# Attention step in a new order: products between transposes, scores and weighted values

## What was changed

The projection moves into the step of the weighted values, so the stage `ST_PROJ` goes away and each later stage comes one step earlier: the first layer's pipeline has 20 steps for 21, the second's 22 for 23. The transposed norm goes to `probT_ps` for `gemm`, and its high and low parts are taken in the norm's own step. TensorE's list is rewoven: the values of the two tiles stand apart, each ahead of one tile's weighted values, and queries and keys run in four pairs between transposes and projection. ScalarE and VectorE get a new order that follows it. The matmuls and their shapes stay the same. The core of the diff (`values`, `queries_keys` and `gate_rows` of ScalarE and `values_norm` of VectorE hold what stood in `body` before):

```diff
-ST_LN1, ST_QK, ST_SCORE, ST_PV, ST_PROJ, ST_LN2, ST_GATE, ST_ROUTE = range(8)
+ST_LN1, ST_QK, ST_SCORE, ST_PV, ST_LN2, ST_GATE, ST_ROUTE = range(7)
...
 # ScalarE
                     def norm_high(s, t):
-                        b = at(s, ST_QK)
+                        b = at(s, ST_LN1)
                         if b is not None:
                             ge(act, qk_mm, NQK * (L + b - 1))
                             act.wait_ge(ln_T, 2 * L + 2 * b + t + 1)
-                            high(hs[b % 2], gemm[t], t, h_hi)
+                            high(hs[b % 2], probT_ps[:, 512 * t:512 * (t + 1)], t, h_hi)
...
-                    def body(s):
-                        attn_high(s, 0)
-                        probs(s, 0)
-                        attn_high(s, 1)
-                        norm_high(s, 0)
-                        probs(s, 1)
-                        norm_high(s, 1)
-                        exps(s, 0)
...
+                    def body(s):
+                        probs(s, 0)
+                        probs(s, 1)
+                        exps(s, 0)
+                        for t in range(2):
+                            values(s, t)
+                        gate_rows(s)
+                        queries_keys(s, range(0, 2))
+                        for t in range(2):
+                            attn_high(s, t)
+                        queries_keys(s, range(2, 4))
+                        for t in range(2):
+                            norm_high(s, t)
                         exps(s, 1)
...
+                        queries_keys(s, range(4, NQK))
...
 # VectorE
                     def body(s):
-                        attn_low(s, 0)
                         softmax_shift(s, 0, 0)
                         softmax_shift(s, 0, 1)
+                        norms = {k: at(s, st) for k, st in enumerate((ST_LN1, ST_LN2)) if at(s, st) is not None}
+                        if norms:
+                            ln_statistics(norms)
+                        values_norm(s, 0)
+                        values_norm(s, 1)
+                        softmax_shift(s, 1, 0)
+                        softmax_shift(s, 1, 1)
+                        if 0 in norms:
+                            ln1(norms[0])
...
+                        attn_low(s, 0)
                         attn_low(s, 1)
                         norm_low(s, 0)
                         norm_low(s, 1)
...
+                        if 1 in norms:
+                            ln2(norms[1])
                         b = at(s, ST_PV)
...
 # TensorE
+                    def free(s, c):
+
+                        b = at(s, ST_LN1)
+                        if b is not None:
+                            pe.wait_ge(h_lo, 4 * L + 4 * b + 2 * c + 2)
+                        b = at(s, ST_GATE)
+                        if l and b is not None:
+                            pe.wait_ge(lg_sb, 2 * b + c + 1)
...
+                    def weighted_values(s, t):
                         b = at(s, ST_PV)
                         if b is not None:
                             i = b % 2
-                            pe.wait_ge(v_sb, 8 * L + 8 * b + 8)
...
+                            pe.wait_ge(v_sb, 8 * L + 8 * b + 4 * t + 4)
+                            pe.wait_ge(pt_sb, 4 * L + 4 * b + 2 * t + 2)
+                            ge(pe, y_gate, 2 * L + 2 * (b - 1) + t + 1)
...
+                    def norm_transposes(s):
+                        b = at(s, ST_LN1)
+                        if b is not None:
+                            for t in range(2):
+                                pe.wait_ge(ln_x, 2 * L + 2 * b + t + 1)
+                                gate = at(s, ST_GATE)
+                                if l and gate is not None:
+                                    pe.wait_ge(lg_sb, 2 * gate + t + 1)
+                                elif at(s, ST_PV) is not None:
+                                    pe.wait_ge(pt_sb, 4 * L + 4 * at(s, ST_PV) + 3 + t)
+                                else:
+                                    free(s - 1, t)
+                                transposes(xh[:, t, :], probT_ps[:, 512 * t:512 * (t + 1)]).then_inc(ln_T, 1)
...
+                    def projection(s):
+                        b = at(s, ST_PV)
+                        if b is not None:
+                            for t in range(2):
+                                ts = slice(t * P, (t + 1) * P)
+                                if b == 0:
+                                    pe.wait_ge(blo_in, 16 * (l + 1))
+                                pe.wait_ge(os_lo, 4 * L + 4 * b + 2 * t + 2)
+                                seven(pe, tbank[t][:, 0:D], lambda s, r: os5[0:r, s, ts],
+                                      lambda s, r: w5[0:r, s, 3 * D:HID], False, PROJ_TAIL).then_inc(pj_mm, 1)
+
+                    def products(s, n0):
+                        b = at(s, ST_QK)
+                        if b is not None:
+                            for n in (n0, n0 + 1):
+                                queries_keys(b, n)
+
+                    def body(s):
+                        prob_transposes(s, 0)
+                        score(s, 0)
+                        values(s, 0)
+                        prob_transposes(s, 1)
+                        weighted_values(s, 0)
+                        values(s, 1)
+                        weighted_values(s, 1)
+                        score(s, 1)
+                        gate_transposes(s)
+                        products(s, 0)
+                        logits(s)
+                        attn_transposes(s)
+                        products(s, 2)
+                        norm_transposes(s)
                         if placed(s) is not None:
                             prefixes(s, placed(s))
...
+                        products(s, 4)
+                        projection(s)
+                        products(s, 6)
```

More of the change, by code:

```diff
@@ L609, in body @@
                                 load_slot_dn(sp, 0, 0)
-                        b = at(s, ST_PROJ)
+                        b = at(s, ST_PV)
                         if b is not None:
@@ L726, in exps, with values, queries_keys, gate_rows @@
                             act.activation(prob[t][:, :, :], prob[t][:, :, :], ACT.Exp, scale=float(HD) ** -0.5).then_inc(s_exp, 1)
-                    def body(s):
-                        attn_high(s, 0)
-                        probs(s, 0)
-                        attn_high(s, 1)
-                        norm_high(s, 0)
-                        probs(s, 1)
-                        norm_high(s, 1)
-                        exps(s, 0)
+                    def values(s, t):
+                        b = at(s, ST_QK)
+                        if b is not None:
+                            i = b % 2
+                            ge(act, pv_mm, 2 * L + 2 * (b - 2) + t + 1)
+                            act.wait_ge(v_mm, 2 * L + 2 * b + t + 1)
+                            vals = gemm[t][:, 0:D].rearrange("p (h o d) -> p h o d", o=2, d=HD)
+                            for half in range(2):
+                                for odd in range(2):
+                                    act.activation(
+                                        vbd[i][odd * SEQ:(odd + 1) * SEQ, 2 * t + half, :, odd * VW:odd * VW + HD],
+                                        vals[half * SEQ:(half + 1) * SEQ, :, odd, :], ACT.Copy).then_inc(v_sb, 1)
+                    def queries_keys(s, ns):
+                        b = at(s, ST_QK)
+                        if b is not None:
+                            for n in ns:
+                                q, g = QK_ITEMS[n]
+                                col = q * (HEADS // HG) + g
+                                act.wait_ge(qk_mm, NQK * (L + b) + n + 1)
+                                act.activation(qkT[q][:, g, :], gemm[n % 2][:, 0:BLK], ACT.Identity,
+                                               bias=bqk[l][:, col:col + 1]).then_inc(qk_sb, 1)
+                    def gate_rows(s):
                         b = at(s, ST_GATE)
@@ L743, in body @@
                                 act.activation(hT[t][0:TAIL, 2, :], bank[0:TAIL, 2 * P:3 * P], ACT.Copy).then_inc(ht_sb, 1)
[L744 to L755, removed]
-                        exps(s, 1)
[L757 to L762, removed]
+                    def body(s):
[11 more added lines that the diff above has]
+                            norm_high(s, t)
+                        exps(s, 1)
+                        queries_keys(s, range(4, NQK))
                     def next_weights():
@@ L766, in next_weights @@
                             split_w1_hi(act, 1, c)
-                    steps(body, {} if l else {NB + ST_PROJ - 1: next_weights})
+                    steps(body, {} if l else {NB + ST_PV - 1: next_weights})
                 @block.vector
@@ L803, in norm_low @@
                     def norm_low(s, t):
-                        b = at(s, ST_QK)
+                        b = at(s, ST_LN1)
                         if b is not None:
```

(107 more changed lines are left out.)

## The computation

```python
ada = silu(t_emb) @ w_ada + b_ada
shift_a, scale_a, gate_a, shift_f, scale_f, gate_f = split(ada, 6, axis=-1)
h = layernorm(x) * (1 + scale_a) + shift_a
q, k, v = split_heads(h @ w_qkv + b_qkv)
attn = softmax(einsum('bhnd,bhmd->bhnm', q, k) * HD ** (-0.5))
o = einsum('bhnm,bhmd->bhnd', attn, v)
x = x + gate_a * (o @ w_proj + b_proj)
h = layernorm(x) * (1 + scale_f) + shift_f      # input of the feed-forward part
...
```

## Baseline

| what | before |
|---|---|
| measured time, median of 3 | 1794.9 us (1791.24 to 1804.01) |
| the profiled execution: its time, its span | 1801.17 us, 1799.4 us |
| TensorE busy | 1603.7 us (89% of the span) |
| VectorE, ScalarE, GpSimd busy | 1065.5 us, 717.3 us, 454.5 us |
| mean granted TensorE clock | 0.915 |
| queries and keys, L290 gemm<-hs,wqk | 235.5 us busy |
| scores, L1046 | 121.3 us busy, 5.4 us idle before |
| weighted values, L1112 | 73.7 us busy, 36.7 us idle before, 33.9 of it ended by VectorE's L794 |

### One profiled run, no edit

The page is one execution under the profiler, slowest core; times in us unless marked ns, Lnnn a source line. Parts: engine busy times, 40 slices in busy tenths (PEclk is TensorE's granted clock), DMA queues, the critical chain, the costliest instruction groups (busy, mean ns, idle before and its releaser), DMA issues. The chain is left out here.

```text
span 1799.4 us, 37677 instructions
## 1 busy us (share of the span) xinstructions
PE 1603.7 (89%) x15108; PEld 1465.6 (81%) x15108; DVE 1065.5 (59%) x2533; ACT 717.3 (40%) x1626; POOL 454.5 (25%) x456
## 2 busy tenths in 40 slices
PE   4699999996699998899999999559999999999993
PEld 1688898885598887789999998448898888888893
DVE  2458677666477776567676765425555555555551
ACT  1366555554344343466555554122222222222220
POOL 1001111102011112001232232523444443444432
PEclk9699889888799999899889898579999999999997
DMA  9735445435456762213323334456878787878755
GB/s 275 176 103 132 131 122 128 109 104 159 132 185 218 223 216 74 68 42 81 94 90 85 94 94 153 159 192 225 256 231 261 226 255 216 277 213 275 211 150 140
DMA packets 137519, 295.78 MB, mean 164 GB/s; under 512 B 23840, under 2 KB 97920, under 8 KB 132352
## 3 DMA queue, kind: packets, MB, share of 16 engines
q1 hardware_dynamic: 118000, 261.15, 46.3%
q0 software_dynamic: 17664, 32.06, 8.1%
q10 hardware_dynamic: 1680, 0.15, 0.1%
HBM read 219.26 MB, written 78.77 MB: 166 GB/s over the span
## 5 line engine op out<-in xcount | busy, mean ns | idle before, releaser
L290 PE MATMUL scores<-hs,up 128*128 128x512 f32 (+1 forms) x1701 | 440.5, 399 | 4.0 <-DVE hs L1439 4.0
L290 PEld LDWEIGHTS scores<-hs,up 128*128 128x128 f32 (+1 forms) x1701 | 309.3, 190 | 61.4 <-DVE hs L1439 5.0
L1422 ACT ACTIVATE gel<-scores,bup 128x512 f32<-128x512 f32 x171 | 117.7, 688 | 420.4 <-PE scores L290 415.3
L1519 DVE CAST gelu_hi<-gel 128x512 fp32r<-128x512 f32 x243 | 108.9, 448 | 287.7 <-ACT gel L1422 287.1
L290 PE MATMUL gemm<-hs,wqk 128*128 128x256 f32 (+1 forms) x1792 | 235.5, 292 | 4.0 <-ACT vbd L753 2.4
L290 PEld LDWEIGHTS gemm<-hs,wqk 128*128 128x128 f32 (+1 forms) x1792 | 228.6, 198 | 6.9 <-ACT vbd L753 4.1
L1587 PE MATMUL probT_ps<-dn,gelu_hi 128*128 128x288 f32 x972 | 207.5, 302 | 0.5 <-DVE y L1462 0.5
L648 POOL TENSOR_TENSOR rstd<-vareps,mhalf 128x2 f32<-128x2 f32 x64 | 45.5, 719 | 630.6 <-DVE vareps L835 485.7
L1587 PE MATMUL gemm<-dn,gelu_hi 128*128 128x288 f32 x972 | 200.3, 295 | 0.0
L1587 PEld LDWEIGHTS probT_ps<-dn,gelu_hi 128*128 128x128 f32 x972 | 164.0, 189 | 16.2 <-issue 1.0
L1521 DVE TENSOR_TENSOR gelu_lo<-gel,gelu_hi 128x512 fp32r<-128x512 f32 x243 | 168.4, 693 | 8.4
(11 more groups left out here) (190 smaller groups left out, 2537.7 us busy)
## 6 DMA issues: line engine op xcount, KB each, us to landing
dn<-dn_d SPq DMA_DIRECT2D x19, 2736.0 KB, 10.3
up<-up_d SPq DMA_DIRECT2D x19, 2304.0 KB, 9.2
rows<-blank SPq DMA_DIRECT2D x33, 588.0 KB, 7.1
moda_bc<-mod_a SPq DMA_DIRECT2D x64, 288.0 KB
modf_bc<-mod_f SPq DMA_DIRECT2D x64, 288.0 KB, 5.9
htok<-rows SPq DMA_DIRECT2D x19, 588.0 KB, 12.8
gate_bc<-gate_a SPq DMA_DIRECT2D x64, 144.0 KB, 3.1
up_d<-up SPq DMA_DIRECT2D x8, 1152.0 KB, 5.6
```

Source lines behind the costliest of these rows:

```text
L290: mm = pe.matmul(dst, stationary(a, rows), moving(b, rows), start=(n == 0), stop=(n == len(PAIRS) - 1))
L1422: act.activation(gel[n % 3][:, :], up_ps[n % 2], ACT.Gelu_apprx_tanh, bias=bias[:, m:m + 1]).then_inc(gelu_sb[l], 1)
L1519: dve.tensor_copy(gelu_hi[n % 3][:, :], gel[n % 3][:, :]).then_inc(g_hi[l], 1)
```

## Expected

The prediction took TensorE to bound both attention stretches, through idle time and half clock. Its terms, 34 + 25 + 10 - 10 = 59 us less, were to bring 1795 us to 1733 us, between 1680 and 1787 us.

## On the chip

Change in run time: -4.4%.

The kernel after the change takes 1713.86 us (median of 10 runs, 1710.23 to 1715.41); the kernel before took 1794.86 us in 10 runs beside it (1781.26 to 1813.49). The ratio is 0.956 with a 95% interval of 0.9531 to 0.959: 4.4% faster, 81 us. The profiled executions took 1710.72 us and 1801.17 us, so that of before lies some 6 us above its median; their spans differ by 90.4 us. The spread is smaller too: 5 us over ten runs, for 32 us before.

What follows compares the result with a forecast made beforehand.

Steps and rivals of the forecast that it cites:

- The wait for the attention bank: Both attention stretches: TensorE's wait before the second half's weighted values, 17.1 and 16.8 us, goes; 34 us less.
- The clock: Both attention stretches: dense products between the sparse runs win back about half of 52 us lost at half clock, 25 us.
- ScalarE's tighter chain: Second exponential before the last four query and key copies: a wait of some 0.3 us in 34 steps, 10 us more.
- One step fewer in each layer: Fill and drain of each layer's pipeline: some 5 us saved in each, 10 us in the sum, an estimate.
- The way it could have ended slower: ScalarE's copies hold TensorE about 1.5 us a step, 51 us, and the clock stays low: 1812 us; slower by over 1%, 0.08.

## Review

### Why the prediction was right, and where it missed

The forecast was 1733 us with a range of 1680 to 1787 us and 0.80 for faster by over 1%; measured were 1713.9 us. (Its terms add up to 59 us less, which is 1736 us and not 1733.) Direction and range held; the gain was 81 us, and of its four terms one was right in size: the clock's gain was put 22 us too low, ScalarE's cost some 9 us too high, and the gain of the saved steps 5 us too high.

**The main cause.** TensorE bounded both attention stretches, and the change gave back its two losses at once. In 13 full steps of each layer its idle time fell from 36.07 to 1.57 us, and its busy time for nearly the same matmuls (8141 and 8145) from 583.74 to 537.01 us, as the granted clock rose from 0.90 and 0.91 to 1.00. That makes 34.5 + 46.7 = 81.2 us of the 90.4 us between the two profiled spans. With the two values products put back behind the second scores and an idle gap put back before the second weighted values, and all else of the change kept but the place of the attention transposes, the kernel took 1789.3 us, no different from before (ratio 0.9994, 0.9965 to 1.0022). So these two, dense products inside the sparse run (the narrow transposes, scores and weighted values) and no gap in it, are what the change is worth, to within the 7.2 us of waits for ScalarE's copies that this kernel has and the one before has not.

**The wait for the attention bank: right.** The second half's weighted values waited for VectorE to read the bank `tbank` for the projection's input, and 34 us of such waits were to go. In the 26 steps it came to 31.0 us before and does not occur after. With it 3.5 us of other idle time went, mostly short stops for which the profile shows no releaser, so that 34.5 us are gone in all.

**The clock: right in direction, half its size, and one of its causes left out.** The forecast laid the fall of the clock to the long sparse run, put what stood at stake at 52 us, taking the work to last twice as long at 0.50, and counted on about half, for which no row stood. All of it came back: the 26 steps had 116.1 us at 0.50 before and none after, and 46.7 us of busy time went. What the forecast left out is that the gap lowers the clock too. With the gap alone put back the kernel took 1760.8 us; 23.9 us of the 26 steps ran at 0.50, and three of the four falls stand right behind the gap and the scores. With the values alone put back behind the scores it took 1741.7 us, also with 23.9 us at 0.50. With both put back it took 1789.3 us, with 92.2 us at 0.50 in an execution that was the slowest of eleven (1803.6 us). The forecast had priced the clock as if the gap did not matter to it. Whether the two together cost more than their sum is not shown: in the medians they add up, 27.9 + 46.9 = 74.8 us against 75.4 us.

The Trainium skill, page "TensorE: Matmul & The Clock Gate", section "A second HAM failure mode: psum-queue depth-cycling", tells of a kernel in which TensorE idles briefly between groups of matmuls while it cycles through PSUM banks, so that the clock swings between its two levels. The trace of the kernel before agrees: a gap of 1.2 us at a PSUM bank, then a clock of 0.50 (1.2 GHz), and later 1.00 (2.4 GHz) again.

**ScalarE's tighter chain: too dear.** The second exponential now stands before the last four query and key copies, which was to cost 0.3 us in each of 34 steps, 10 us. (These copies run in 32 steps, 16 blocks in each layer.) In the 26 steps the waits for these copies come to 0.6 us in all; the whole idle time left is 1.57 us.

**One step fewer in each layer: half its size.** It was to save 5 us a layer. From the first norm transposes to the second block's weighted values, and from the last such block to the feed-forward part, the first layer's ends took 66.30 + 45.73 us and take 69.45 + 37.97 us, 4.6 us less; in the second layer, 57.47 + 89.21 against 57.89 + 88.36 us, they take 0.4 us less. The rest of the span's difference is the start, 3.2 us earlier, and 1 us in the feed-forward part.

**The way it could have ended slower** needed ScalarE's copies to hold TensorE for 1.5 us a step and these gaps to keep the clock low. Such gaps did not arise. Whether they would keep the clock low is open: with gaps of 0.7 us put among the queries and keys the kernel took 1743.8 us and the clock fell behind none of them, while gaps of 0.9 us beside the weighted values lowered it in some steps.

### What to carry to other kernels

Where TensorE is the bound and its granted clock lies below 1.00, look at what stands around the fall: narrow products, transposes and a wait in one row. Close the wait and put dense work of another stage of the pipeline into the row, both, since here the kernel lost 46.9 us of the 81 us again with the gap alone put back, and 27.9 us with the dense work alone taken out of the row. Price such a gap by its length and by the clock that goes with it: about 1 us of idle time a step cost 25.3 us by itself and 12.0 us of extra busy time, most of it clock.

### What had not been expected of the hardware

The same step does not always lose its clock. In the kernel before, the first three full steps of the first layer took 20.51 us each at full clock, gap and all; then 22.87, 24.52 and 23.48 us. Windows of the kernel before around the first fall, and TensorE's timeline there:

```profile
core 0: us, PE busy (x) PEld busy (x) DVE busy (x) ACT busy (x) POOL busy (x), PEclk, DMA share, GB/s
180.00:182.00 2.00, 1.52 (x52) 1.51 (x55) 1.81 (x7) 0.78 (x1) 0.00 (x0) 1.00 1.10 261
182.00:184.00 2.00, 1.41 (x56) 1.24 (x50) 1.38 (x5) 0.00 (x0) 0.00 (x0) 1.00 0.43 101
184.00:186.00 2.00, 2.00 (x16) 1.96 (x13) 1.93 (x4) 0.62 (x3) 0.00 (x0) 0.83 0.04 8
186.00:188.00 2.00, 2.00 (x11) 2.00 (x10) 2.00 (x6) 1.69 (x6) 0.00 (x0) 0.50 0.00 0
```

```profile
180.48 1.13 PE L1112 MATMUL tbank<-vbd,probT 128*64 128x38 f32 x32 [1.19 <-DVE os L794]
181.54 1.13 PE L1046 MATMUL scores<-qkT,qkT 18*64 18x64 f32 x37
183.26 0.85 PE L1046 MATMUL scores<-qkT,qkT 18*64 18x64 f32 x27 [0.59 <-issue]
```

There a stop of 0.59 us inside the scores, which the profile puts to "issue" (it shows nothing that TensorE waited for), came on top of the 1.19 us. The traces show what such stops go with. Before and after the change and in the five experiments there are 30 of them in the 26 steps, and every one ends 1.25 to 1.63 us after the end of a 16 KB transfer on the DMA queue that the page of before lists as `q8 instruction: 120, 1.97, 0.5%`. So TensorE most likely waits there for its own instructions; no run changes this traffic, so that the cause is not shown. In the kernel with the values put back behind the scores all four falls of the first layer stand behind such a stop, of 0.43 to 1.14 us. But a fall does not need one: the second layer's 13 steps of the kernel before have none and ran 54.6 us at 0.50, and the kernel with gap and values both put back has none in its 26 steps and ran 92.2 us at 0.50.

The clock's price was also smaller than its share of time says. The Trainium skill, page "TensorE: Matmul & The Clock Gate", section "HAM oscillation — how this bites in real kernels", takes half of the time at half clock as lost. By the clocks of 0.90 and 0.91 the estimate would be 0.10 x 298.97 + 0.09 x 320.84 = 58.8 us in the 26 steps; the busy time fell by 46.7 us. The measurement decides here. The trace of the kernel before shows why: the same 64 scores took 2.72 us at 0.50 and 1.65 us at 1.00 (1.6 times), and the same 14 matmuls of the values 3.53 and 1.96 us (1.8 times); neither doubled. In this order:

```profile
323.69:326.41 2.72, 2.72 (x65) 2.61 (x64) 1.08 (x3) 0.00 (x0) 0.00 (x0) 0.50 0.02 6
161.03:162.68 1.65, 1.65 (x67) 1.58 (x64) 1.52 (x6) 0.00 (x0) 0.00 (x0) 1.00 0.64 164
208.07:211.60 3.53, 3.53 (x16) 3.53 (x15) 3.46 (x8) 1.16 (x4) 0.00 (x0) 0.50 0.00 0
162.68:164.64 1.96, 1.96 (x18) 1.96 (x15) 1.93 (x4) 0.62 (x3) 0.00 (x0) 1.00 0.00 0
```
